# Projections and attention fused batch by batch, queries and keys kept in SBUF, logits of four heads by four row groups

## Chip, cores and metric

The kernel runs on one core of one Trainium2 chip. The metric is the device time of one execution in microseconds (us). The engines are PE (TensorE, with PEld for its weight loads), DVE (VectorE), ACT (ScalarE), POOL (GpSimd) and SP (SyncE, which issues DMAs).

## The reference, cut to what matters

Everything is float32. There are 8 batches of 256 rows of 512 elements, 16 heads of 32.

```
h = layernorm(x)                                  # (8, 256, 512)
q = rms_norm(h @ w_q.T + b_q, g_q)                # 16 heads x 32
k = rms_norm(ctx @ w_k_img.T + b_k_img, g_k_img)  # ctx: 256 rows a batch
v = ctx @ w_v_img.T + b_v_img
x = x + softmax(q k^T / sqrt(32)) v @ w_o.T + b_o
h2 = layernorm(x)
logits = h2 @ router_weight.T + router_bias       # 8 experts, top 2
x = x + sum over the 2 experts of weight * (act(h2 @ gate_up) @ down + bias)
```

The reference takes the first 257 context tokens as image tokens. The context has 256, so the text branch of the attention is empty, and the image branch is all there is.

## The kernel before

Each float32 operand that goes through a fast matmul (type fp32r) is split into a high part (a rounded copy, by ACT) and a low part (the rest, by DVE or POOL). A product is three matmuls, high by high, high by low and low by high; `three` issues them for four chunks of 128 contraction rows, so one projection unit is 12 matmuls of 128x512.

Every engine has its own instruction stream, written by a loop over steps `s`, and waits on semaphores. What stands in which step is set by hand (`unit_at`, `peak_at`, `probs_at`, `values_at`, `route_at`). The work falls into three stages.

1. Projections, `project` (`L350` to `L352`): per batch six units (queries, keys, values, two halves of 128 rows each), whose results are normalised, transposed on PE (`turn`, `L357`) and split again. `store_heads` writes the transposed queries and keys to HBM (`qs`, `ks`), head by head, and the values to `vs`.
2. Attention. `stack` on SP reads queries and keys back (`qst`, `kst`) so that high and low parts lie on top of each other in 96 partitions: then one matmul with 96 contraction rows makes all three products of a head. `peak` (`L399`, two matmuls a head) makes the logits whose row maximum DVE reduces (`mx`, `L690`); `send_max` (`L410`) transposes the maxima and a DMA puts them into partition 96 of `qst`; `probs` (`L422`) makes the logits again, transposed, less the maximum; ACT takes the exponential (`pt`, `L997`); `values` (`L437`) multiplies four heads at once by four column groups of 32, with the values and with ones for the sum; DVE inverts the sum (`rec`, `L846`) and divides (`of`). The peaks of batch b+1 are made beside the probabilities of batch b. There are three banks of PSUM for peaks and two for probabilities, and `qst` and `kst` are held three times over.
3. `out_project`, the second layernorm, the router, the choice of two experts and the sorting of rows by expert (`route_at`, `place`, `tiles`), interleaved with attention; and then 23 tiles of 256 rows through the experts (`gate_up` `L566` to `L568`, `down`), each with its weights fetched by an indirect DMA and split.

The matmul of the attention before:

```
e.matmul(bank[k][:, t * 256:(t + 1) * 256], qst[i][0:96, h, t * 128:(t + 1) * 128],
         kst[i][0:96, h, :], start=True, stop=True)
```

`values` in both kernels, four column groups `j`:

```
done = e.matmul(bank[4][32 * j:32 * j + 32, half_ * 256:half_ * 256 + 256], lhs,
                pt[(4 * v + j) % 6][:, t * 256:(t + 1) * 256], start=t == 0, stop=t == 1)
```

## Time and profile before

| what | us |
|---|---|
| median of 3 runs (lowest, highest) | 994.84 (993.12, 1002.89) |
| the profiled execution, its own time | 1001.03 |
| its span, first to last instruction | 999.2 |
| mean granted TensorE clock (1 is 2.4 GHz, 0.5 is 1.2 GHz) | 0.906 |
| busy in the span: PE, DVE, ACT, POOL | 834.2, 708.3, 459.8, 316.5 |

The page gives busy time by engine, a strip of 40 slices, the DMA queues, the chain of work that ended last, and groups of equal instructions. Busy time of PE counts overlapping records once and includes the latency of each matmul, so the pace of matmuls is read from their starts in the timeline.

### The profile page before, as it was taken

The numbers are of one execution on the slowest core, as the hardware profiler recorded it, in microseconds if no ns is written. First come the engines' busy times: TensorE is split into PE (matmuls) and PEld (weight loads), VectorE is DVE, ScalarE is ACT, GpSimd is POOL, SyncE is SP. The second block draws the span as 40 slices with busy tenths as digits, with TensorE's granted clock in tenths as the row PEclk, the third lists the DMA queues.
The fourth block names the chain that finished last, engine by engine and source line by source line (L and its number), as shares of the span: only waits on it lengthen the run. The fifth ranks groups of instructions, "written<-read, shape, count | busy, mean of one in ns | idle before, by whom it ended". The sixth has DMA issues, their size and how long they took to land.

```text
span 999.2 us, 15387 instructions
## 1 busy us (share of the span) xinstructions
PE 834.2 (83%) x5737; PEld 710.2 (71%) x5737; DVE 708.3 (71%) x1461; ACT 459.8 (46%) x788; POOL 316.5 (32%) x304
## 2 busy tenths in 40 slices
PE   5999996668874657868872489999999999999995
PEld 4788885556653536546542389999999999999994
DVE  5887773646854655757654389888988989988872
ACT  4333331133531323333321276776767767677661
POOL 0111110331212132213232534545445354453512
PEclk9999998768996978978885599999999999999997
DMA  9445657696596959755413747778678687786820
GB/s 363 142 169 170 225 154 191 166 285 157 131 55 149 84 138 127 110 113 55 58 51 35 259 173 243 242 221 256 194 241 244 216 255 211 236 246 205 258 55 0
DMA packets 44844, 171.92 MB, mean 172 GB/s; under 512 B 10054, under 2 KB 10566, under 8 KB 33892
## 3 DMA queue, kind: packets, MB, share of 16 engines
q1 hardware_dynamic: 23428, 77.81, 35.2%
q0 software_dynamic: 21328, 93.15, 31.0%
q8 instruction: 45, 0.74, 0.4%
q14 instruction: 27, 0.22, 0.1%
q10 hardware_dynamic: 16, 0.01, 0.0%
HBM read 132.89 MB, written 41.57 MB: 175 GB/s over the span
## 4 chain that ended last, share of the span: by engine, by line
PE 67%; DMA 13%; DVE 10%; issue 4%; ACT 2%; SPq 2%; POOL 0%; POOLq 0%; DVEq 0%
PE bank L350 10%; PE bank L351 10%; PE bank L352 10%; DMA kst<-ks 9%; PE bank L566 9%; PE bank L568 9%; PE bank L567 9%; PE bank L437 5%; PE bank L357 4%; DVE rec L846 3%; DVE mx L690 2%; PE bank L399 2%; PE bank L422 1%; DMA ks<-qtl 1%; DMA slot<-cmt,si 1%
## 5 line engine op out<-in xcount | busy, mean ns | idle before, releaser
L566 PE MATMUL bank<-xh,eh 128*128 128x256 f32 x736 | 211.0, 287 | 5.0 <-issue 3.6
L568 PE MATMUL bank<-xh,el 128*128 128x256 f32 x736 | 209.0, 284 | 0.0
L567 PE MATMUL bank<-xl,eh 128*128 128x256 f32 x736 | 209.0, 284 | 0.0
L887 DVE TENSOR_TENSOR el<-raw,eh 128x2048 fp32r<-128x2048 f32 x69 | 158.6, 2299 | 11.1 <-ACT eh L1069 11.1
L690 DVE TENSOR_REDUCE mx<-bank 128x2 f32<-128x512 f32 x128 | 83.8, 668 | 89.1 <-PE bank L399 89.0
L566 PEld LDWEIGHTS bank<-xh,eh 128*128 128x128 f32 x736 | 141.7, 193 | 7.3 <-issue 3.8
L567 PEld LDWEIGHTS bank<-xl,eh 128*128 128x128 f32 x736 | 141.8, 193 | 1.8
L568 PEld LDWEIGHTS bank<-xh,el 128*128 128x128 f32 x736 | 141.5, 192 | 0.0
L1069 ACT ACTIVATE eh<-raw 128x2048 fp32r<-128x2048 f32 x69 | 131.8, 1910 | 21.1 <-DMA out<-ob 18.6
L997 ACT ACTIVATE pt<-bank 128x512 f32<-128x512 f32 x128 | 74.1, 588 | 139.6 <-PE bank L422 132.3
L399 PE MATMUL bank<-kst,qst 96*128 96x256 f32 x256 | 64.5, 343 | 57.1 <-DMA kst<-ks 53.9
L399 PEld LDWEIGHTS bank<-kst,qst 96*128 96x128 f32 x256 | 46.7, 222 | 69.6 <-DMA kst<-ks 55.2
L1084 ACT ACTIVATE up<-bank,gb 128x256 f32<-128x256 f32 x92 | 43.7, 475 | 106.2 <-DVE ga L910 106.2
L1224 POOL DMA_INDIRECT out<-ys,ti x46 | 81.1, 1762 | 33.0 <-ACT ys L1098 20.1
L846 DVE RECIPROCAL rec<-bank 128x128 f32<-128x128 f32 x64 | 60.5, 949 | 36.1 <-PE bank L437 29.7
L350 PE MATMUL bank<-eh,ah 128*128 128x512 f32 x184 | 73.8, 401 | 3.1 <-DVE al L924 3.1
L352 PE MATMUL bank<-eh,al 128*128 128x512 f32 x184 | 73.4, 399 | 0.0
L351 PE MATMUL bank<-el,ah 128*128 128x512 f32 x184 | 73.4, 399 | 0.0
L422 PE MATMUL bank<-qst,kst 97*128 97x256 f32 x256 | 59.3, 318 | 12.4 <-ACT pt L997 4.8
L910 DVE TENSOR_SCALAR ga<-bank,gb 128x256 f32<-128x256 f32 x92 | 44.1, 480 | 28.3 <-PE bank L568 22.5
L1175 POOL TENSOR_TENSOR ol<-of,oh 128x256 fp32r<-128x256 f32 x30 | 22.0, 732 | 132.8 <-ACT oh L1006 132.8
L979 ACT ACTIVATE sqj<-pf 128x512 f32<-128x512 f32 x32 | 20.2, 632 | 93.3 <-DVE pf L680 93.3
(184 smaller groups left out, 1792.3 us busy)
## 6 DMA issues: line engine op xcount, KB each, us to landing
qst<-qs SPq DMA_DIRECT2D x24, 512.0 KB
kst<-ks SPq DMA_DIRECT2D x24, 512.0 KB
hb<-hr SPq DMA_DIRECT2D x16, 260.0 KB, 2.1
xt<-in_x SPq DMA_DIRECT2D x8, 512.0 KB, 5.4
wraw<-in_w SPq DMA_DIRECT2D x4, 1024.0 KB, 6.3
cr<-in_ctxT SPq DMA_DIRECT2D x8, 512.0 KB, 6.3
qs<-qth SPq DMA_DIRECT2D x32, 128.0 KB, 2.8
qs<-qtl SPq DMA_DIRECT2D x32, 128.0 KB, 2.7
```

The lines of the kernel that those rows point to most:

```text
L350: e.matmul(o, lh[c], rh[c], start=c == 0, stop=False)
L351: e.matmul(o, lh[c], rl[c], start=False, stop=False)
L352: done = e.matmul(o, ll[c], rh[c], start=False, stop=c == n - 1)
L399: done = e.matmul(bank[k][:, t * 256:(t + 1) * 256], qst[i][0:96, h, t * 128:(t + 1) * 128], kst[i][0:96, h, :], start=True, stop=True)
L566: e.matmul(o, lh, xh[p][:, c, :], start=c == 0, stop=False)
L567: e.matmul(o, lh, xl[p][:, c, :], start=False, stop=False)
L568: done = e.matmul(o, ll, xh[p][:, c, :], start=False, stop=c == C - 1)
L690: e.tensor_reduce(mx[b % 2][:, :, n], bank[peak_bank(b, n)][:].rearrange("p (t n) -> p t n", t=2), AX, ALU.max).then_inc(up_, 1)
L846: own.done(e.reciprocal(rec[:, 128 * a:128 * a + 128], bank[4][:, 256 + 128 * a:384 + 128 * a]))
L887: e.tensor_tensor(wl[p][:, part, :], raw[part][:, 0:GW], wh[p][:, part, :].bitcast(F32), ALU.subtract).then_inc(S_(f"e_lo{part}"), 1)
L1069: e.activation(wh[p][:, part, :], raw[part][:, 0:GW], ACT.Copy).then_inc(S_(f"e_hi{part}"), 1)
L1224: e.indirect_dma_start(out, bass.IndirectOffsetOnAxis(ap=ti[:, 2 * i + r:2 * i + r + 1], axis=0), ys[r][:], None, bounds_check=T - 1, oob_ ...
```

## The change

The stages 1 and 2 become one loop. A batch has a period of 24 steps (`PERIOD`); every function has a fixed offset from the batch's start, and in one period the engines project batch b, do the attention of batch b-1 and route batch b-2. Queries and keys are no longer written to HBM and read back: their high and low parts stay where the transposes leave them, with head j of group g in partitions 32j to 32j+31. `peak` and `probs` take four heads at once: each of the three products is a matmul of 32 contraction rows in one of four row groups, and the four heads write four banks (`quad`). One reduction by DVE then covers the four banks (128x2048), and so does one exponential. The maxima reach the logits by a fourth product, with a selecting matrix `sel` and a copy `nm` of the transposed maxima, in place of partition 96 and its DMA. There is one `quad` for peaks and probabilities together, one bank (6) for all transposes of a batch, handed on in a fixed order (`turn_bank`), two banks for all projections and routing, and one buffer for the normalised row block `hn`, the context and the attention's output. The scaling of the layernorm and the copy of the values move from DVE to ACT, the low part of the context from DVE to POOL. The keys' gain is multiplied into the queries', and the values' bias is multiplied through the output matrix once (`fold_bias`) instead of being added to each value. The experts' stage is not touched.

```diff
-    return h4 * 4 + cb
+
+UNITS = (("k", 0), ("q", 0), ("k", 1), ("q", 1), ("v", 0), ("v", 1))
+UNIT_AT = (0, 3, 6, 9, 12, 15)
+TURN_AT = (7, 10, 13, 16)
+PEAK_AT = tuple(18 + 4 * g for g in range(4))
+PROB_AT = tuple(24 + 4 * g for g in range(4))
+VALUE_AT = tuple(26 + 4 * g for g in range(4))
+OUT_AT = (42, 45)
+ROUTER_AT = 52
+LAST = PERIOD * B + 70
+
+
+def due(s, offset):
+
+    b, rest = divmod(s - offset, PERIOD)
+    return b if rest == 0 and 0 <= b < B else None
+
+
+def due_next(s, offset):
+
+    b = due(s, offset)
+    return b + 1 if b is not None and b + 1 < B else None
+
+
+
+TURN = [("x", 0, 0), ("x", 0, 1)]
+for _s in range(LAST):
+    for _i in range(4):
+        if due(_s, TURN_AT[_i]) is not None:
+            TURN.append(("h", due(_s, TURN_AT[_i]), _i))
+    for _t in range(2):
+        if due_next(_s, 18 + 2 * _t) is not None:
+            TURN.append(("x", due_next(_s, 18 + 2 * _t), _t))
+    for _g in range(4):
+        if due(_s, PEAK_AT[_g] + 3) is not None:
+            TURN.append(("m", due(_s, PEAK_AT[_g] + 3), _g))
+    for _t in range(2):
+        if due(_s, 47 + 3 * _t) is not None:
...
+            def turn_bank(n):
+
+                P.wait_ge(S_("turn_dve"), by_dve(n))
+                P.wait_ge(S_("turn_act"), by_act(n))
+
...
-            def peak(b, n):
-                i = b % 3
-                k = peak_bank(b, n)
-                P.wait_ge(S_(f"d_st{i}"), 96 * (b // 3 + 1))
-                if b == 0 and n < 9:
...
+
+                if i < 2:
+                    P.wait_ge(S_("resid"), 2 * (b - 2) + i + 1)
+                elif i == 2:
+                    P.wait_ge(S_("chosen"), b - 1)
+                elif i == 3:
+                    P.wait_ge(S_("counted"), b - 1)
+                elif i == 4:
...
+            def peak(b, g):
+
+                kh, qh = (kqh[i][b % 2] for i in range(2))
+                kl, ql = (kql[i][b % 2] for i in range(2))
+                P.wait_ge(S_("turn_dve"), by_dve(TURN_OF["h", b, 3] + 1))
+                P.wait_ge(S_("peak_out"), 4 * b + g)
+                P.wait_ge(S_("prob"), 4 * b + max(0, g - 1))
+                for t in range(2):
+                    for m, (l, r) in enumerate(((qh, kh), (qh, kl), (ql, kh))):
+                        for j in range(4):
+                            p = slice(32 * j, 32 * j + 32)
+                            done = e.matmul(quad[:, j, t * 256:(t + 1) * 256], l[p, g, t * 128:(t + 1) * 128], r[p, g, :],
+                                            start=m == 0, stop=m == 2)
+                done.then_inc(S_("peak"), 1)
+
+            def turn_max(b, g):
+                P.wait_ge(S_("peak_out"), 4 * b + g + 1)
+                turn_bank(TURN_OF["m", b, g])
+                turn(bank[6], mx[:].rearrange("p t n -> p (t n)"), 2).then_inc(S_("turned"), 1)
+
+            def probs(b, g):
+
+                kh, qh = (kqh[i][b % 2] for i in range(2))
+                kl, ql = (kql[i][b % 2] for i in range(2))
+                n = TURN_OF["m", b, g]
+                P.wait_ge(S_("turn_act"), by_act(n + 1))
+                P.wait_ge(S_("sel_set"), 1)
+                P.wait_ge(S_("peak_out"), 4 * b + min(4, g + 2))
+                P.wait_ge(S_("prob"), 4 * b + g)
+                for t in range(2):
+                    for m, (l, r) in enumerate(((kh, qh), (kh, ql), (kl, qh))):
+                        for j in range(4):
+                            p = slice(32 * j, 32 * j + 32)
+                            e.matmul(quad[:, j, t * 256:(t + 1) * 256], l[p, g, t * 128:(t + 1) * 128], r[p, g, :],
+                                     start=m == 0, stop=False)
+                    for j in range(4):
+                        p = slice(32 * j, 32 * j + 32)
+                        done = e.matmul(quad[:, j, t * 256:(t + 1) * 256], sel[p, g, :], nm[g % 2][p, :], start=False, stop=True)
                 done.then_inc(S_("logit"), 1)
 
             def values(b, g):
...
+            def reduce_peak(b, g):
+                n = 4 * b + g
+                P.wait_ge(S_("peak"), n + 1)
+                if n:
+                    P.wait_ge(S_("turned"), TURN_OF["m", (n - 1) // 4, (n - 1) % 4] + 1)
                 else:
-                    P.wait_ge(S_("peak"), NH * b + n - 9 + 1)
-                    up_ = S_("peak_out")
-                P.wait_ge(S_("max_turned"), 2 * (b - 1))
-                e.tensor_reduce(mx[b % 2][:, :, n], bank[peak_bank(b, n)][:].rearrange("p (t n) -> p t n", t=2),
-                                AX, ALU.max).then_inc(up_, 1)
+                    P.wait_ge(S_("dve_own"), 1)
+                e.tensor_reduce(mx[:].rearrange("p t (j k) -> p j t k", k=32)[:, :, :, g], quad[:].rearrange("p j (t n) -> p j t n", t=2),
+                                AX, ALU.max, negate=True).then_inc(S_("peak_out"), 1)
...
-            def stack(b, n):
-                i = b % 3
-                if b == 0:
...
-                else:
-                    P.wait_ge(S_("value"), 4 * (b - 3) + 4)
-                if n == 6:
-                    load_values(b)
-                    return
-                kind, q = divmod(n, 3)
-                dst, src = ((qst, qs), (kst, ks))[kind]
-                plane = ((0, 0, 1), (0, 1, 0))[kind][q]
-                P.wait_ge(S_(f"d_s{kind}"), 128 * (b + 1))
-                e.dma_start(dst[i][32 * q:32 * q + 32, :, :].bitcast(F32).rearrange("p h n -> p (h n)"), src[b][plane]
-                            ).then_inc(S_(f"d_st{i}"), 16)
-
...
+            def norm_scale(b, t):
+                P.wait_ge(S_("ln_shift"), b + 1)
+                P.wait_ge(S_("turned"), TURN_OF["x", b, t - 1] + 1 if t else TURN_OF["x", b - 1, 1] + 1 if b else 0)
+                e.activation(hn[:], xt[:, t, :], ACT.Identity, scale=rs[:, t:t + 1], bias=sh[:, t:t + 1]).then_inc(S_("ln_out"), 1)
+
...
+            def value_copy(b, t):
+                P.wait_ge(S_("proj"), 6 * b + 5 + t)
+                P.wait_ge(S_("value"), 4 * (b - 1))
+                e.activation(vt[b % 2][:, t * D:(t + 1) * D], bank[4 + t], ACT.Copy).then_inc(S_("v_out"), 1)
+
+            def max_copy(b, g):
+                P.wait_ge(S_("turned"), TURN_OF["m", b, g] + 1)
+                P.wait_ge(S_("logit"), 4 * b + g - 1)
+                e.activation(nm[g % 2][:], bank[6][:, 0:256], ACT.Copy).then_inc(S_("turn_act"), 1)
+
+            def probs(b, g):
+                v = 4 * b + g
+                P.wait_ge(S_("logit"), v + 1)
+                P.wait_ge(S_("value"), v - 1)
+                P.wait_ge(S_("w_lo"), 4)
+                P.wait_ge(S_("bv_wo"), 1)
+                e.activation(pt[v % 2][:].rearrange("p j n -> p (j n)"), quad[:].rearrange("p j n -> p (j n)"), ACT.Exp,
+                             scale=SCALE).then_inc(S_("prob"), 1)
...
+            def row_copy(b, t):
+                P.wait_ge(S_("turned"), TURN_OF["r", b, t] + 1)
+                P.wait_ge(S_("logits"), b)
+                e.activation(h2t[t][:], bank[6], ACT.Copy).then_inc(S_("h2t"), 1)
+                P.wait_ge(S_("h2t"), 2 * b + t + 1)
+                e.sem_inc(S_("turn_act"), 1)
...
+                if due_next(s, 17) is not None:
+                    context_high(due_next(s, 17))
+                for g in range(4):
+                    if due(s, PEAK_AT[g] + 3) is not None:
+                        max_copy(due(s, PEAK_AT[g] + 3), g)
+                for g in range(4):
+                    if due(s, PROB_AT[g]) is not None:
+                        probs(due(s, PROB_AT[g]), g)
+                    if due(s, VALUE_AT[g] + 3) is not None:
+                        out_high(due(s, VALUE_AT[g] + 3), g)
+                for t in range(2):
+                    if due(s, OUT_AT[t] + 4) is not None:
+                        normalise(due(s, OUT_AT[t] + 4), t)
+                    if due(s, 48 + 3 * t) is not None:
+                        row_copy(due(s, 48 + 3 * t), t)
+                if due(s, 54) is not None:
+                    P.wait_ge(S_("gap"), due(s, 54) + 1)
                     e.activation(ee[:], dd[:], ACT.Exp).then_inc(S_("gap_exp"), 1)
-                if route_at(s, 13) is not None:
-                    b = route_at(s, 13)
+                if due(s, 59) is not None:
+                    b = due(s, 59)
                     P.wait_ge(S_("sc_turned"), b + 1)
                     P.wait_ge(S_("biased"), 2 * b)
```

`due(s, n)` is the batch whose offset is n at step s. The other waits of `project` name what the routing of batch b-2 must have finished, since it shares the banks 4 and 5.

On PE the row of the attention before, at the end of the projections, goes head by head, peaks and probabilities in turn in banks of their own:

```order
L399 MATMUL bank<-kst,qst 128x256 [waits peak_out,d_st1]
L399 MATMUL bank<-kst,qst 128x256
L422 MATMUL bank<-qst,kst 128x256 [waits ones_row,d_m0]
L422 MATMUL bank<-qst,kst 128x256
L399 MATMUL bank<-kst,qst 128x256 [waits peak_out]
L399 MATMUL bank<-kst,qst 128x256
L422 MATMUL bank<-qst,kst 128x256 x2
```

On PE of the changed kernel, in the middle of a period, from group 2 of batch b-1 on (`sc` are scores of the routing):

```order
L375 MATMUL quad<-qh,kh 128x256 [waits peak_out]
...
L287 MATMUL bank<-wh,hth 128x512 [waits counted]
...
L294 MATMUL bank<-ident,mx 128x128 [waits turn_dve]
L294 MATMUL bank<-ident,mx 128x128
L294 MATMUL bank<-ident,pf 128x128 [waits turn_act,normed]
L294 MATMUL bank<-ident,pf 128x128 x3
L394 MATMUL bank<-pt,vt 32x256 [waits divided,prob]
L394 MATMUL bank<-pt,vt 32x256 x7
L394 MATMUL bank<-pt,onef 32x256 x8
L451 MATMUL bank<-ident,sc 24x128 [waits kq_out,score3]
L451 MATMUL bank<-ident,sc 24x128
L287 MATMUL bank<-wh,cth 128x512 [waits s3t]
```

Projections, attention and routing now stand in one row, and a projection waits for a count of the routing (`counted`).

On ACT before, in the attention, exponentials of single heads stand between the short copies:

```order
L997 ACTIVATE pt<-bank 128x512 [waits logit]
L1017 ACTIVATE h2t<-bank 128x512 [waits logits,hr_turned]
L997 ACTIVATE pt<-bank 128x512 [waits logit]
L1017 ACTIVATE h2t<-bank 128x512 [waits logits,hr_turned]
L997 ACTIVATE pt<-bank 128x512 [waits value,logit]
```

On ACT of the changed kernel, from the end of batch b's projections to the first exponentials of the next period:

```order
L952 ACTIVATE qh<-bank 128x4x128 [waits turned]
L926 ACTIVATE hn<-xt,sh,rs 128x512 [waits ln_shift]
L958 ACTIVATE vt<-bank 128x512 [waits proj]
L941 ACTIVATE cth<-cr 128x1024 [waits d_c]
L979 ACTIVATE oh<-of 128x256 [waits divided]
...
L971 ACTIVATE pt<-quad 128x2048 [waits value,logit]
L991 ACTIVATE h2t<-bank 128x512 [waits logits,turned]
L963 ACTIVATE nm<-bank 128x256 [waits h2t,turned]
L986 ACTIVATE hr<-xb,nmb,rsb 128x512 [waits d_hr1,shift2]
```

The copy `oh`, for which the output projection waits, stands behind a head, a layernorm row block, a value block and the context; the copy `h2t`, which empties the transposes' bank, stands behind a 128x2048 exponential.

On DVE of the changed kernel, between the last peaks of a batch and `counted` (the second row of `run`):

```order
L661 TENSOR_REDUCE mx<-quad 128x4x2 [waits turned,peak]
L668 RECIPROCAL rec<-bank 128x128 [waits divided,value]
L651 TENSOR_TENSOR kl<-bank,kh 128x4x128 [waits logit,turn_hi]
L629 TENSOR_TENSOR pf<-bank,bi 128x512 [waits proj]
L668 RECIPROCAL rec<-bank 128x128
L674 TENSOR_TENSOR of<-bank,rec 128x256 [waits o_lo,dve_own]
L740 TENSOR_TENSOR pos<-bank,run 128x16 [waits ranked]
L743 TENSOR_TENSOR run<-bank,run 128x8 [waits dve_own]
```

Before, the same row of DVE had reductions of single heads and no projection between them:

```order
L690 TENSOR_REDUCE mx<-bank 128x2 [waits peak]
L846 RECIPROCAL rec<-bank 128x128
L690 TENSOR_REDUCE mx<-bank 128x2 [waits peak]
L853 TENSOR_TENSOR of<-bank,rec 128x256 [waits o_lo_pool,dve_own]
L757 TENSOR_TENSOR pos<-bank,run 128x16 [waits ranked]
L760 TENSOR_TENSOR run<-bank,run 128x8 [waits dve_own]
```

## Rows read from the trace of the kernel before

**Rows 1.** Two stages: busy us of PE, PEld, DVE, ACT, POOL, granted clock, DMA.

```profile
0.00:150.00 150.00, 136.97 (x661) 112.17 (x662) 110.55 (x208) 56.88 (x109) 20.08 (x39) 1.00 0.61 204
...
220.00:517.00 297.00, 219.09 (x1848) 158.51 (x1841) 188.97 (x484) 101.43 (x205) 71.71 (x83) 0.84 0.69 106
```

**Rows 2.** The chain that ended last, in order of time: start, us, what.

```profile
287.13 23.78 DMA kst<-ks
...
388.16 11.17 DMA kst<-ks
```

**Rows 3.** The same chain: router of 128 rows, two peaks, two calls of `values`.

```profile
258.33 0.79 PE bank L466 x8
...
333.56 0.24 PE bank L399 x2
...
334.03 1.86 PE bank L437 x32
...
359.84 3.62 PE bank L437 x32
```

**Rows 4.** Timeline of PE in the projections, the last two at four transposes.

```profile
80.42 0.39 PE L351 MATMUL bank<-wl,cth 128*128 128x512 f32 x1
80.65 0.40 PE L352 MATMUL bank<-wh,ctl 128*128 128x512 f32 x1
...
81.59 0.60 PE L357 MATMUL bank<-ident,pf 128*128 128x128 f32 x4
81.94 0.48 PE L350 MATMUL bank<-wh,cth 128*128 128x512 f32 x1
```

**Rows 5.** Timeline of PE at an output projection, the idle time ahead in brackets.

```profile
456.27 0.77 PE L350 MATMUL bank<-wohi,oh 128*128 128x512 f32 x1 [2.16 <-DVE ob L773]
456.83 0.63 PE L351 MATMUL bank<-wolo,oh 128*128 128x512 f32 x1
457.26 0.63 PE L352 MATMUL bank<-wohi,ol 128*128 128x512 f32 x1
```

**Rows 6.** Timeline of weight loads, in `values` (four column groups) and in the experts.

```profile
313.40 0.20 PEld L437 LDWEIGHTS bank<-pt,vb 128*32 128x32 f32 x4 [0.23 <-issue]
...
700.09 0.19 PEld L568 LDWEIGHTS bank<-xh,el 128*128 128x128 f32 x1
700.20 0.19 PEld L566 LDWEIGHTS bank<-xh,eh 128*128 128x128 f32 x1
```

**Rows 7.** Groups on DVE: busy us, mean ns of one, idle time ahead.

```profile
L690 DVE TENSOR_REDUCE mx<-bank 128x2 f32<-128x512 f32 x110 | 72.0, 669 | 76.4 <-PE bank L399 76.2
L846 DVE RECIPROCAL rec<-bank 128x128 f32<-128x128 f32 x44 | 41.8, 950 | 26.3 <-PE bank L437 19.9 <-remote 6.4
...
L657 DVE TENSOR_TENSOR qtl<-bank,qth 128x512 fp32r<-128x512 f32 x32 | 22.0, 688 | 21.9 <-ACT qth L974 21.9
...
L887 DVE TENSOR_TENSOR el<-raw,eh 128x2048 fp32r<-128x2048 f32 x69 | 158.6, 2299 | 11.1 <-ACT eh L1069 11.1
```

**Rows 8.** Groups on ACT.

```profile
L997 ACT ACTIVATE pt<-bank 128x512 f32<-128x512 f32 x94 | 54.3, 589 | 106.1 <-PE bank L422 98.8 <-issue 7.1
...
L1006 ACT ACTIVATE oh<-of 128x256 fp32r<-128x256 f32 x22 | 9.2, 417 | 31.0 <-DVE of L853 25.9 <-issue 5.1
L1012 ACT ACTIVATE hr<-xb,nmb,rsb 128x512 f32<-128x512 f32 x10 | 8.2, 815 | 2.7 <-DVE nmb L708 2.6
...
L967 ACT ACTIVATE cth<-cr 128x1024 fp32r<-128x1024 f32 x4 | 4.2, 1042 | 0.0
```

**Rows 9.** A group on POOL.

```profile
L1175 POOL TENSOR_TENSOR ol<-of,oh 128x256 fp32r<-128x256 f32 x22 | 16.1, 733 | 101.5 <-ACT oh L1006 101.5
```

**Rows 10.** Waits: who for whom, us in total, times, longest.

```profile
PEld bank L437 <- issue: 20.4, 62, 1.3
```

**Rows 11.** Timeline of PE: first projection and last batch's output projection.

```profile
12.68 0.80 PE L350 MATMUL bank<-wh,qst 128*128 128x512 f32 x1 [2.78 <-DVE qst L627]
...
516.71 0.76 PE L350 MATMUL bank<-wohi,oh 128*128 128x512 f32 x1 [1.10 <-DVE ob L773]
```

More of the change, by code:

```diff
@@ L21 @@
 HD = 32
+PERIOD = 24
 C = 4
@@ L142, with by_dve, by_act @@
+TURN_OF = {k: n for n, k in enumerate(TURN)}
+BY_DVE = [k[0] in "hx" for k in TURN]
+def by_dve(n):
+    return sum(BY_DVE[:n])
+def by_act(n):
+    return n - by_dve(n)
 class Program:
@@ L1055, in scalar @@
[L1055 to L1060 removed]
+                    e.activation(s3t[:], bank[4][0:24, 0:256], ACT.Copy).then_inc(S_("s3t"), 1)
             def split_high(i, part):
@@ L1361, in sync @@
+            e.dma_start(slot.rearrange("(p n) o -> p (n o)", p=128), skips).then_inc(S_("d_slot"), 16)
+            for s in range(LAST):
+                if due(s, 20) is not None and due(s, 20) + 2 < B:
+                    load_context(due(s, 20) + 2)
+                    load_x(due(s, 20) + 2)
+                if due(s, 21) is not None:
+                    load_residual(due(s, 21))
+                if due(s, 57) is not None:
+                    b = due(s, 57)
                     for t in range(2):
@@ L1439 @@
         "in_cst": cst,
+        "in_sel": sel,
         "in_cm": cm,
```

1068 lines of the change are left out of this document (435 added, 633 removed).

## Prediction, made before the changed kernel was run

> **What bounds the kernel now.** I read the stages first, then the chain of work that ended last, then the timeline and the groups. In the first 150 us PE is the bound: 137 us busy at full clock. From 220 to 517 us it is busy 219 of 297 us at a granted clock of 0.84 [rows 1]. The chain says where the gaps are: PE waits for the stacked keys to come back from HBM, 23.78 us at one batch, 11.17 at another [rows 2] (the chain has six such pieces, a batch each). The last batch's output projection starts at 516.71 us and the first projection at 12.68 [rows 11], so the eight batches take 504 us, 63 each. What comes after 516.71, 482.5 us to the end of the span, the change leaves as it is but for a few instructions in another order.
>
> So the change removes the wait that the profile shows. The question is what one period of the new loop costs. I work it out from PE's own work and from the stops between the engines.
>
> **PE's work in a period.** Matmuls of 512 columns follow each other in 0.23 us [rows 4], so a unit of 12 takes 2.77. Six projection units and two output units: 22.2. Ten sets of four transposes at about 0.4 (0.35 to the next matmul's start, 0.60 with the latency [rows 4]): 4. Four calls of values at 1.86 [rows 3]: 7.4. The router, twice 0.79 [rows 3]: 1.6. A peak or probability matmul of 256 columns takes 0.12 at full clock [rows 3]. In the change a peak of four heads is 2x3 such slots if the four row groups run side by side, 0.71 us; the probabilities 2x4 slots, 0.95. Four of each: 6.6. Ranks, scores and biases: 1. The sum is 43 us. The same sum for before is 44 (64 slots of 0.12 are 7.7). The change therefore saves PE almost nothing; it can win only by the waits.
>
> **What it moves on the other engines.** DVE gives up the layernorm's scaling, the values' bias and the context's low part, and reduces 4x2048 columns where it reduced 16x512. One 2048-column pass is between 2.27 (0.669 less a fixed 0.135, four times, plus the fixed part; the subtraction of 2048 columns takes 2.299) and four times 0.669 [rows 7]; I take 2.3, the nearest form. DVE's work per period is then some 43 us: as much as PE's. An exponential of 2048 columns is between 1.9 and four times 0.589 [rows 8]; I take 1.9. ACT has 25 us and POOL 16 a period. None of the four is full. But each quad is written by PE, read by DVE or ACT and written again, all four heads at once, with one quad for both uses and one bank for all transposes. Before, there were five banks for these and a head was 0.67 of DVE and 0.59 of ACT.
>
> **The stops in one period.** I follow the queues with the durations above, starting when PE has issued the last value unit.
> - Output projection. ACT has to copy the last head (0.6, after PE's transposes), scale the row block (0.82), copy the values (0.6) and the context (1.04), then `oh` (0.42), and POOL subtracts (0.73) [rows 8, 9]. With the handovers 5.0 us, against 0.7 of PE work: a stop of 4.3.
> - Maxima of group 0: behind DVE's reduction, residual and row block: 1.5; the transposed rows, then, 0.7.
> - Maxima of group 1: bank 6 is emptied by `h2t`, which stands on ACT behind the exponential of group 0: 2.7; and 1.4 more for the next row block.
> - The third unit behind `chosen`: 0.8. Probabilities of group 2 behind a reduction: 1.9.
> - The fourth unit behind `counted`: DVE has after the reduction two reciprocals (0.95), a low part (0.69), a bias (0.69), a division (0.4) and `pos`, `run`: 4.2 us [rows 7], of which PE covers 0.95 with the probabilities: 3.3.
> - Transposes behind `nm` 0.6; fifth unit behind `s3t` 1.4; values of group 3 behind their exponential 1.5; small ones 0.9.
> They add to 21, and the period to 64 us at full clock. All stops are in series on PE: hardly any of its work hides another's.
>
> **The sum.** Start to the end of batch 0's units: 42.5 (PE's row begins with the two layernorm transposes, and DVE's with the first weight and constants: the first unit can begin at about 18, against 12.68; six units are 16.6, `fold_bias` 3.4, waits for weights 4.5). The first period has no output projection and no routing: 34 of PE work and 13 of the stops, 47. Six full ones: 384. From there to the last output projection, with no projection units (24 of PE work) but all of the attention's hand-overs (23): 47. Together 520.5, against 516.7 before: +4.
>
> Two terms come on top. The clock: before, a gap of 2.16 us is followed by matmuls 0.43 apart, half clock [rows 5]; a call of values takes 3.62 in place of 1.86 [rows 3]; and the stage's mean of 0.84 means about a third of the time at 1.2 GHz [rows 1]. The new loop has the same busy share (43 of 64) and gaps of 1.4 to 4.3 us. Each us at half clock loses half of the share that PE works in it, about a third of a us. A tenth of the time at half clock costs 2 us a period, a third 7; I take 4, near the lower middle because the long DMA waits are gone: +30 over 7.5 periods. The change of row groups: before, entering the column groups of `values` shows 0.33 us a time as "issue" [rows 10]; the new loop has 16 more such edges, so 0 to 5 us a period, much of it inside stops; I take 1: +8.
>
> So the profiled span goes from 999.2 to about 1041, +42; the profiled execution took 1001.03 in all, 1.8 beyond its span, and stands 6 above the median of 994.84, so on the median +42 is 1037.
>
> The Trainium skill bears on the edges and the groups. "TensorEngine Tiling (Array Packing)", section Key Properties, says that a change of tiling mode drains the engine; that speaks for the upper end of the last term, and no row of before shows row groups. Its section PSUM Bottleneck says that after a fourfold speedup of TensorE the emptying of PSUM may be the bound: here it is, since the time PE saves goes into waits for DVE and ACT. "TensorE: Matmul & The Clock Gate", Part 3, gives 3.07 times for four row groups of 512 columns: by that, an estimate, the 6.6 us would be 8.6, and the total 12 higher.
>
> **The rivals.**
> - *The row groups don't run side by side* (the change doesn't do what it says). Four column groups do: their four loads of 32 columns together take 0.20 [rows 6]. But full loads of 128 columns come 0.11 to 0.12 apart in the experts [rows 6], and the change has one load of 128 columns for every matmul of 256. If loads share one path, each group of four takes 0.47 in place of 0.12: 20 us a period more on PE, of which 15 are not inside a stop. Eight times that is +119: 1155. For it: no row shows loads of 128 columns overlapping. Against it: the column groups, whose loads could have been in series and are not. By the page just named, loads into another row group overlap with work in progress; that is against this rival.
> - *The engines run ahead of each other, and the stops halve* (faster). It needs ACT's `h2t` and `oh` and DVE's `run` to be early, that is the previous period's backlog to be gone. DVE has 43 us of work in 64, so it has room. Period 53: 42.5 + 42 + 318 + 45 = 447, with 25 for clock and edges 472: -45, so 950. It decides at a period of about 59, clock included: below that the change wins, above it loses.
> - *The clock stays high and the edges cost nothing*: 998, no change.
>
> **How the numbers follow.** Forecast, slower by the stops: 0.60 (1005 to 1080). Row groups in series: 0.12 (1110 to 1160). Stops halved: 0.19 (930 to 985). No change: 0.09 (about 995). The predicted time is the likeliest one's, 1037. The range leaves out the serial case and the fast half of the faster one: 965 to 1110. 1% is about what a measurement of this kernel can tell from none. Slower by over 1%: 0.60 + 0.12 = 0.72, less a little for the forecast's low edge, 0.71; faster 0.20; within 1% 0.09.
>
> **What the changed profile would show.** Waits for DMA `kst<-ks` gone, and in their place PE's output projection waiting for POOL's `ol`, about 4 us, 7 times; the unit behind DVE's `run` about 3, and the maxima's transposes behind ACT's `h2t`. Four peaks' starts nearly together and 0.12 from one group to the next (0.47 if the rival holds). DVE's reduction 2.3, exponential 1.9. A clock of 0.8 to 0.9 from 40 to 550 us, the last output projection at about 558, and 482 us after it as before. The prediction is wrong if the period is under 59, or if the tail moves.

## The result and the profile after

The changed kernel takes 1078.34 us in the median (1076.15 to 1085.99), the kernel before 994.45 in the same runs (990.62 to 1002.89): a ratio of 1.0849, 95% interval 1.0812 to 1.0887, so 8.5% or 84 us slower. I had forecast 1037, +42, with a range of 965 to 1110.

The page and the groups of the profile after; the first rows answer to [rows 7] and [rows 8].

```profile
PE 874.1 (81%) x7057; PEld 715.5 (66%) x7057; DVE 697.1 (65%) x1343; ACT 473.3 (44%) x740; POOL 326.9 (30%) x303
...
L971 ACT ACTIVATE pt<-quad 128x2048 f32<-128x2048 f32 x32 | 59.9, 1873 | 141.1 <-PE quad L379 141.1
L661 DVE TENSOR_REDUCE mx<-quad 128x8 f32<-128x2048 f32 x32 | 73.3, 2291 | 58.0 <-PE quad L353 56.5
```

One reduction of 2048 columns takes 2.29 us and one exponential 1.87, as I took them. The stages of the profile after (from the first projection to batch 0's output projection, six periods to that of batch 6, the last stretch to that of batch 7, the way to the first expert matmul, the experts), and then one period alone; the columns are those of [rows 1]:

```profile
18.80:106.73 87.93, 70.33 (x554) 50.51 (x552) 50.50 (x73) 33.38 (x52) 14.31 (x17) 0.88 0.14 44
106.73:535.80 429.07, 329.46 (x3078) 235.64 (x3078) 236.46 (x485) 132.99 (x220) 94.97 (x101) 0.88 0.12 35
535.80:593.16 57.36, 38.90 (x418) 25.25 (x418) 26.88 (x57) 13.32 (x18) 10.25 (x11) 0.76 0.08 28
593.16:645.90 52.74, 16.87 (x66) 12.60 (x66) 21.06 (x74) 8.41 (x10) 16.71 (x15) 0.56 0.39 99
645.90:1078.30 432.40, 416.69 (x2936) 390.03 (x2936) 355.67 (x639) 278.81 (x434) 187.18 (x154) 0.98 0.66 208
```

```profile
248.80:322.40 73.60, 56.53 (x513) 40.29 (x513) 39.60 (x82) 22.45 (x37) 16.03 (x18) 0.87 0.11 34
```

Six periods take 429.1 us, 71.5 each, where before eight batches took 63 each. The last output projection starts at 593.16, where it started at 516.71 [rows 11]: 76.5 of the profiled difference (1078.3 against 999.2) arise there, and the tail has 485.1 in place of 482.5.

The loads `kst<-ks` of [rows 2] are gone from the chain. In their place stand short waits between engines. TensorE's waits from 100 to 550 us in the profile after (who for whom, us in total, times, longest):

```profile
PE bank L287 <- POOL ol L1149: 24.8, 7, 5.0
PE bank L294 <- ACTq L993: 15.1, 6, 2.5
PE bank L287 <- DVE run L743: 13.6, 6, 2.4
PE bank L294 <- DVE htl L593: 11.5, 11, 2.8
PE quad L375 <- DVE mx L661: 10.9, 7, 1.7
PE bank L294 <- ACT hr L986: 10.1, 12, 1.7
PE bank L287 <- issue: 9.2, 5, 2.2
PE bank L394 <- ACT pt L971: 4.9, 5, 1.0
```

The last of several engines that a stop waits for is named. There is one of each kind in a period: the output projection behind `ol`, the maxima's transposes behind `h2t` (L993 is its release of bank 6), the fourth unit behind `run`, the probabilities behind the reduction, the fifth unit behind `s3t` (the "issue" row, about 2 a time). In the period 248.8 to 322.4 the stops add up to 17.0 us, the rest of its 73.6 is PE's 56.5 (it is the longest of the six; in the mean of the six the stops are 16.6 and PE's busy time 54.9).

### The profile page after: what moved, and what is told of

The parts are those of the page before. It is cut to its first block, busy times and chain, and to the rows that moved or that the text cites. A ratio compares the mean times of both kernels' runs of the same rounds, so it can differ in the third digit from the quotient of the medians.

```text
span 1078.3 us, 17590 instructions
## 1 busy us (share of the span) xinstructions
PE 874.1 (81%) x7057; PEld 715.5 (66%) x7057; DVE 697.1 (65%) x1343; ACT 473.3 (44%) x740; POOL 326.9 (30%) x303
## 4 chain that ended last, share of the span: by engine, by line
PE 70%; DVE 10%; issue 8%; ACT 8%; DMA 2%; POOL 1%; another core or an unknown queue 1%; POOLq 0%; SPq 0%; DVEq 0%; ACTq 0%
PE bank L287 10%; PE bank L289 9%; PE bank L288 9%; PE quad L536 8%; PE quad L535 8%; PE quad L537 8%; PE bank L394 6%; PE bank L294 5%; PE quad L375 2%; DVE mx L661 2%; ACT pt L971 2%; PE bank L429 2%; PE quad L353 2%; DVE rec L668 1%; ACT hr L986 1%
## 5 line engine op out<-in xcount | busy, mean ns | idle before, releaser
L535 PE MATMUL quad<-xh,eh 128*128 128x256 f32 x736 | 210.4, 286 | 5.2 <-issue 3.7
L536 PE MATMUL quad<-xl,eh 128*128 128x256 f32 x736 | 209.5, 285 | 0.0
L537 PE MATMUL quad<-xh,el 128*128 128x256 f32 x736 | 208.3, 283 | 0.0
L860 DVE TENSOR_TENSOR el<-raw,eh 128x2048 fp32r<-128x2048 f32 x69 | 158.5, 2298 | 10.6 <-ACT eh L1052 10.6
L535 PEld LDWEIGHTS quad<-xh,eh 128*128 128x128 f32 x736 | 140.6, 191 | 7.7 <-issue 3.9
L536 PEld LDWEIGHTS quad<-xl,eh 128*128 128x128 f32 x736 | 140.8, 191 | 1.8
L537 PEld LDWEIGHTS quad<-xh,el 128*128 128x128 f32 x736 | 140.0, 190 | 0.0
L971 ACT ACTIVATE pt<-quad 128x2048 f32<-128x2048 f32 x32 | 59.9, 1873 | 141.1 <-PE quad L379 141.1
L661 DVE TENSOR_REDUCE mx<-quad 128x8 f32<-128x2048 f32 x32 | 73.3, 2291 | 58.0 <-PE quad L353 56.5
L1194 POOL DMA_INDIRECT out<-ys,ti x46 | 79.8, 1735 | 31.6 <-ACT ys L1081 18.8
L668 DVE RECIPROCAL rec<-bank 128x128 f32<-128x128 f32 x64 | 58.9, 942 | 20.8 <-PE bank L394 17.8
L287 PE MATMUL bank<-wh,cth 128*128 128x512 f32 x128 | 56.9, 444 | 10.1 <-issue 9.2
L883 DVE TENSOR_SCALAR ga<-quad,gb 128x256 f32<-128x256 f32 x92 | 44.2, 480 | 28.3 <-PE quad L537 24.2
L394 PE MATMUL bank<-pt,vt 128*32 128x256 f32 x512 | 42.9, 463 | 13.3 <-ACT pt L971 12.3
```

Of the source, the lines that this page charges most:

```text
L287: e.matmul(o, lh[c], rh[c], start=c == 0, stop=False)
L394: done = e.matmul(bank[7][32 * j:32 * j + 32, half_ * 256:half_ * 256 + 256], lhs, pt[v % 2][:, j, t * 256:(t + 1) * 256], start=t == 0, s ...
L535: e.matmul(o, lh, xh[p][:, c, :], start=c == 0, stop=False)
L536: e.matmul(o, lh, xl[p][:, c, :], start=False, stop=False)
L537: done = e.matmul(o, ll, xh[p][:, c, :], start=False, stop=c == C - 1)
L661: e.tensor_reduce(mx[:].rearrange("p t (j k) -> p j t k", k=32)[:, :, :, g], quad[:].rearrange("p j (t n) -> p j t n", t=2), AX, ALU.max, ...
```

## The experiments

All ratios are to the kernel before on the same chip, so the gain of an experiment is its ratio less 1.0849, times 995 us. That difference is uncertain by 6 to 9 us. One doubt comes on top. The changed kernel itself was not run on the experiments' chips, and the kernel before took 998 to 1008 us there, against 994 beside the changed kernel. If what made the kernel before longer there doesn't touch the fused loop, every gain is 5 to 15 us smaller than stated. No run settles it, so the table at the end of this section gives both, and the lengths of the periods, which need no ratio.

### Are the stops in series?

**rows_first.** ScalarE's row blocks and row copies go ahead of the exponentials, and TensorE turns a row block behind the quad's work:

```diff
+                for t in range(2):
+                    if due(s, OUT_AT[t] + 4) is not None: normalise(...)
+                    if due(s, 48 + 3 * t) is not None: row_copy(...)
                 for g in range(4):
                     if due(s, PROB_AT[g]) is not None:
```

> The changed kernel with another order on two engines: ScalarE makes the row blocks and their turned copies (h2t) ahead of the exponentials of the same step, and TensorE turns the row block after the quad's matmuls of that step. Theory (stops in series): the wait behind h2t (15.1 us in 6, 2.5 each) goes and the one behind hr (1.2 each) shrinks, and since nothing else runs on TensorE in them, nearly all comes back: 2.5 to 3.5 a period, 18 to 25 us in all, 1054 to 1060. Rival (the stop is only moved: the next buffer, the quad or bank 6, is late as well): within 5 us of 1078.

1.0585 (1.0535 to 1.0636): -26 us. The waits for L993 (15.1) are gone and those for `hr` fell from 10.1 to 3.4, but most of this comes back as a wait for the exponential, 20.7 where it was 4.9. Over the six periods the stops fell by 12 us and PE's busy time by 7:

```profile
PE bank L394 <- ACT pt L971: 20.7, 13, 4.6
...
PE bank L294 <- ACT hr L986: 3.4, 7, 1.8
```

**oh_early.** `out_high` of group 3 directly behind the heads' copy, ahead of `norm_scale`, `value_copy` and `context_high`.

> The changed kernel with ScalarE's copy oh of the last head group put ahead of the layernorm block hn, the value copy and the context's copy, which stand before it now. Theory (stops in series): the output projection's stop (24.8 us in 7, 3.5 each) shrinks by what ScalarE does first, 0.8 + 0.6 + 1.05 less an overlap, about 2.0 a period: 12 to 16 us in all, 1063 to 1066. Rival (the delayed hn, or the context's low part on GpSimd, takes the wait's place): within 4 us of 1078.

1.0745 (1.0682 to 1.0807): -10 us, below the 12 to 16 of the theory, but within the uncertainty of it. The wait for `ol` fell from 24.8 to 4.2, but the bias of `add_base` ends just behind it on VectorE and took part of its place:

```profile
PE bank L287 <- DVE xb L754: 8.4, 5, 1.7
PE bank L287 <- POOL ol L1151: 4.2, 2, 2.4
```

**place_early.** `place(b)` directly behind `reduce_peak` of group 3.

> The changed kernel with VectorE's place (pos, run: what releases bank 5 for the fourth unit) put right behind the reduction of group 3 instead of behind two reciprocals, a low part, a bias and a division. Theory (stops in series): the stop before the fourth unit (13.6 us in 6, 2.4 each) goes but for some tenths: 2.1 a period, 12 to 15 us in all, about 1065. Rival (VectorE's total work sets the end of the period, and an order changes nothing of it): within 4 us of 1078.

1.0747 (1.0696 to 1.0798): -10 us. `run` is gone from TensorE's waits. The unit that stood behind it, and that now starts directly behind the probabilities, still pays for what came before: it starts at half clock. The direction is that of the theory, its size was too large (12 to 15). With an uncertainty of 6, neither this -10 nor that of oh_early is far from its rival's 4.

**reordered.** The three together.

> The changed kernel with the three orders of rows_first, oh_early and place_early together. By the ratios to the kernel before, they brought 26, 10 and 10 us alone. Theory (the stops are in series on TensorE, and each is a wait of its own): the gains add, -46: about 1032, periods of about 65. Rival (taking one stop away makes the next buffer late, so that two of the gains are the same microseconds): 1040 to 1050. In both the fused kernel stays behind the 995 of the kernel before; 995 or less would mean that the stops were more than their own length.

1.0195 (1.0120 to 1.0269): -65 us, more than the 46 of the three alone (the 19 between them are uncertain by some 14). One period of it, and its six periods, columns as above:

```profile
297.99:361.76 63.77, 51.18 (x514) 37.44 (x514) 39.73 (x82) 22.73 (x39) 16.02 (x17) 0.95 0.14 43
103.43:486.15 382.72, 309.04 (x3079) 225.23 (x3079) 236.43 (x485) 134.39 (x222) 95.20 (x101) 0.94 0.12 39
```

Against the period above the stops fell by 4.4 us, from 17.0 to 12.6, and PE's busy time by 5.3 with the same matmuls (x513, x514), because the granted clock rose from 0.87 to 0.95. Over the six periods it is 26 us of stops and 20 of busy time. So the clock gave nearly as much as the stops themselves. DVE's and ACT's busy times are the same to 0.3 us: neither total sets the period.

**half_reduce.** The reduction reads half of the keys (`[:, :, :, 0:128]`).

> The changed kernel with the maxima taken over half of each head's keys (the other half left out of the reduction only), so that VectorE's reduction is half as long, 1.2 for 2.3 us, four times a period. Theory (VectorE counts only where TensorE stands behind it: probabilities behind the reduction 1.7, the fourth unit behind run 2.4, maxima behind a reduction 1.1): 2 to 3 us a period with the clock's share, 1055 to 1063. Rival (VectorE's work as a whole paces the loop): 4.6 a period, 1041 or less. Second rival (other waits end at the same time): within 5 us of 1078.

1.0617 (1.0566 to 1.0668): -23 us, the upper end of the theory's range, and well short of the rival; 4.6 less of VectorE's work a period would have been 37. Only the places where TensorE stands behind the reduction count: the wait for `mx` fell from 10.9 to 3.8, that for `htl` from 11.5 to 3.6. The trace shows less than the ratio: the six periods are 0.5 us shorter in the mean (71.0), since PE's busy time grew by 1.0 while the stops fell by 1.5, and 8 us are saved only behind them, in the last stretch before the last output projection (49.3 for 57.4, at a clock of 0.90 for 0.76). That the stops behind the reduction are worth 2 to 3 us a period is therefore not shown.

### Do the four row groups run side by side?

**group_by_group.** In `peak` and `probs`:

```diff
-                    for m, (l, r) in enumerate(((qh, kh), (qh, kl), (ql, kh))):
-                        for j in range(4):
+                    for j in range(4):
+                        for m, (l, r) in enumerate(((qh, kh), (qh, kl), (ql, kh))):
```

> The changed kernel with the two inner loops of peak and probs exchanged: the three products of one head follow each other in one row group before the next head's, the same matmuls in number and shape. If the four row groups run side by side only when neighbours in the queue go to different groups (what the timeline shows: four starts within some ns, 0.115 us from one four to the next), each four slots become three or four times as many: 9 to 12 slots where 3 stood. That is 0.7 to 1.05 us a half, 1.4 to 2.1 a call, eight calls a period: +11 to +16 a period, +90 to +130 us in all, about 1190. Rival (TensorE's own overlap of loads and matmuls does the same in any order, or these matmuls lie inside stops anyway): under +20.

1.0903 (1.0837 to 1.0969): +5 us, no more than the uncertainty. The rival held, and the trace says why. A peak's timeline in the changed kernel, and then in this one (start, us; four records a row):

```profile
254.94 0.39 PE L353 MATMUL quad<-kh,qh 32*128 32x256 f32 x4
255.16 0.29 PE L353 MATMUL quad<-kl,qh 32*128 32x256 f32 x4
255.28 0.29 PE L353 MATMUL quad<-kh,ql 32*128 32x256 f32 x4
255.40 0.28 PE L353 MATMUL quad<-kh,qh 32*128 32x256 f32 x4
```

```profile
261.44 0.41 PE L353 MATMUL quad<-kh,qh 32*128 32x256 f32 x4
261.67 0.30 PE L353 MATMUL quad<-kl,qh 32*128 32x256 f32 x4
261.79 0.30 PE L353 MATMUL quad<-kh,ql 32*128 32x256 f32 x4
261.91 0.30 PE L353 MATMUL quad<-kh,qh 32*128 32x256 f32 x4
```

In the queue of group_by_group the three products of head 0 stand first, then those of head 1. In its trace the four heads' first products start within 30 ns, ahead of head 0's second: TensorE ran the row groups side by side in either order of its queue; here the fourth head's first product stands nine places behind the first head's. The loop order therefore couldn't tell what the row groups are worth, and I needed one_group.

**one_group.** `p = slice(0, 32)` in place of `slice(32 * j, 32 * j + 32)` in `peak` and `probs`, so that all four heads of a group are computed from the rows of the first.

> The changed kernel with all four heads of a group computed from the first row group (rows 0 to 31 of the stacked keys and queries), so that the logits and maxima are four times those of one head; the same number of matmuls. Exchanging the loops (group_by_group) changed nothing, since TensorE took the four row groups side by side in either order; here it can't. Theory (the row groups give a full factor of four): 12 slots of 0.117 us in place of 3 a half of a peak and 16 in place of 4 in the probabilities, 4.9 us more for a peak and its probabilities together, 19.6 a period; a part lies in stops and a part is given back by the clock, as I had priced the serial case: +90 to +157 us, 1170 to 1235. Rival (the slots lie inside the stops, since the quad waits for VectorE and ScalarE anyway): under +60.

1.3082 (1.3002 to 1.3162): +222 us, above my range. Its peak, and one period of it:

```profile
294.76 0.74 PE L353 MATMUL quad<-kh,qh 32*128 32x256 f32 x4
295.34 0.64 PE L353 MATMUL quad<-kl,qh 32*128 32x256 f32 x4
295.82 0.64 PE L353 MATMUL quad<-kh,ql 32*128 32x256 f32 x4
296.30 0.64 PE L353 MATMUL quad<-kh,qh 32*128 32x256 f32 x4
```

```profile
338.69:438.96 100.27, 86.34 (x514) 68.25 (x514) 39.82 (x82) 22.67 (x37) 15.96 (x18) 0.78 0.08 27
```

Four matmuls take 0.48 us where they took 0.12, the full factor of four. Of the 28 us that a period grows, 19.6 are these slots at full clock. The stops shrank by only 3 (to 13.9 from 17.0), and the rest, some 11, goes with the clock, which fell from 0.87 to 0.78 though PE was busy for 86 of 100 us. So little of the attention's matmuls lies inside stops, and the row groups are worth more than I had priced.

The Trainium skill, "TensorE: Matmul & The Clock Gate", Part 3, The mechanism, says that loads into another row group are pulled ahead but that matmuls start in strict order. The loads agree: in group_by_group those of the second products start at 261.55, ahead of their matmuls at 261.67 and beside the first products. The starts of group_by_group don't agree, and the measurement decides. Its 3.07 times is for four row groups of 512 columns, which no run here has; at 256 columns 0.48 to 0.12 is four times.

### What was the removed wait worth?

**before_no_reload.** The kernel before, with this in `stack`, and `peak` waiting for the first load of each buffer only, so that batches 3 to 7 are computed from queries and keys of the first three:

```diff
+                if b >= 3:
+                    return
                 P.wait_ge(S_(f"d_s{kind}"), 128 * (b + 1))
```

> The kernel before with the loads of the stacked keys and queries left out for batches 3 to 7, which are computed from the keys and queries of batches 0 to 2 in the same three buffers; projections, their stores and the values' loads stay. It prices the wait that the change removes. TensorE waited 53.9 us in 7 for these loads, 40 of it in the last five batches by the chain's pieces. If that wait is all that the loads cost: 950 to 960, with the clock's share 940. If another wait stands behind it (VectorE's head by head copies, the maxima's own transfers): 975 or more.

0.9631 (0.9572 to 0.9690): -37 us, in the range of the first theory. TensorE's wait for these loads fell from 53.9 us in 7 to 20.8 in 3:

```profile
PE bank L399 <- DMA kst<-ks: 20.8, 3, 9.3
```

33 us of waiting gone gave 37. Scaled to all 53.9, the wait that the change removes is worth about 60 us (an estimate, in proportion). The change lost 84, so by the same estimate its new loop costs about 144 that the old one didn't.

### The clock

**filled.** `fill(bank[4], 12)` ahead of the wait for `ol`, and `fill(bank[7], 8)` ahead of `turn_max` of group 1:

```diff
+            def fill(o, n):
+                for _ in range(n):
+                    e.matmul(o, WH[3][:, 0:128], WH[3][:, 0:D], start=True, stop=True)
```

> The changed kernel with matmuls that compute nothing put into two of TensorE's stops: 12 of 512 columns into bank 4 ahead of the first output projection of a batch (2.8 us at full clock, in a stop of 3.5) and 8 into bank 7 ahead of the maxima's transposes of group 1 (1.8 us in a stop of 2.5). Theory (a good part of the excess over my sum is the clock, which falls after such a stop): the half clock behind these two stops goes, 2 to 3 us a period, 1055 to 1065. Rival (the clock falls for the other stops all the same, or the filling runs over the stop's end): 1076 to 1095, and the granted clock of 150 to 550 us as before or only the filled stretches longer.

1.0846 (1.0782 to 1.0910): unchanged. The clock did what the theory says at the filled place. An output projection in the changed kernel behind its stop, and the same in filled:

```profile
322.41 0.50 PE L287 MATMUL bank<-wh,oh 128*128 128x512 f32 x1 [3.50 <-POOL ol L1149]
322.75 0.43 PE L288 MATMUL bank<-wl,oh 128*128 128x512 f32 x1
322.97 0.63 PE L289 MATMUL bank<-wh,ol 128*128 128x512 f32 x1
```

```profile
319.46 3.02 PE L411 MATMUL bank<-wh 128*128 128x512 f32 x12 [1.58 <-DVE xb L763]
322.31 0.39 PE L287 MATMUL bank<-wh,oh 128*128 128x512 f32 x1
322.54 0.40 PE L288 MATMUL bank<-wl,oh 128*128 128x512 f32 x1
```

From the third matmul on 0.43 apart (half clock) in the one, 0.23 in the other. But the filling could begin only 1.6 us into the stop, behind `add_base`, and ran over its end (`ol` was ready at 321.34, the output projection started at 322.31), which took back what the clock gave. In the mean of the six periods the stops fell by 3.0 us and PE's busy time grew by 4.5, with the filling in it. As a measure of the clock's cost it is inconclusive.

**refilled.** reordered, with TensorE's own work moved into the stops that were left:

```diff
-UNIT_AT = (0, 3, 6, 9, 12, 15)
-TURN_AT = (7, 10, 13, 16)
+UNIT_AT = (0, 2, 6, 9, 12, 15)
+TURN_AT = (7, 10, 12, 16)
```

with unit 4 called behind the quad's work of its step, `turn_norm` ahead of `out_project`, and `add_base` at the head of VectorE's step.

> reordered with TensorE's own work moved into the stops that were left in it (in one period of its trace: 4.6 or 3.4 us before the output projection behind the bias and GpSimd, 2.3 before the fifth unit, 1.6 and 1.0 before values behind an exponential, 1.7 behind a reduction): the second unit goes between the probabilities of group 0 and the peak of group 2, the fifth behind the probabilities of group 3, the layernorm's first transposes ahead of the output projection, the third set of heads' transposes one step earlier, and VectorE's bias (add_base) ahead of the other work of its step. Theory (the stops set the period, and with them the clock): 5 to 8 of some 12 us of stops go, half a us of clock with each: periods of 56 to 59, 970 to 990, faster than the kernel before. Rival (the chain through the one quad, four times peak, reduction, probabilities and exponential, has become the bound: twice 4 handovers of 2 to 2.5 us and 7 us of matmuls are under 30, so I don't expect it; or VectorE's 40 us): 1015 to 1028.

1.0308 (1.0266 to 1.0349): 11 us behind reordered, neither theory nor rival. One period, and the stretch in it where the clock fell:

```profile
301.72:370.32 68.60, 57.56 (x515) 42.56 (x514) 39.74 (x82) 22.67 (x38) 15.56 (x17) 0.85 0.11 40
```

```profile
324.82 0.66 PE L294 MATMUL bank<-ident,hr 128*128 128x128 f32 x4
327.29 0.58 PE L375 MATMUL quad<-qh,kh 32*128 32x256 f32 x4 [1.82 <-DVE mx L663]
...
329.29 3.58 PE L429 MATMUL bank<-rw,h2t 128*128 128x8 f32 x16
332.73 0.67 PE L294 MATMUL bank<-ident,mx 128*128 128x128 f32 x2
333.14 0.79 PE L287 MATMUL bank<-wh,cth 128*128 128x512 f32 x1
333.73 0.63 PE L288 MATMUL bank<-wl,cth 128*128 128x512 f32 x1
```

The stops are shorter than in reordered (11.0 against 12.6) but the busy time is 6.4 longer, at a clock of 0.85 against 0.95; in the mean of the six periods 1.6 less of stops and 4.2 more of busy time. With no unit between them, transposes, a stop, the probabilities and the router follow each other; the router takes 3.58 at half clock (1.95 in the changed kernel) and the unit behind it starts at half clock too.

**refilled_b** puts the second unit back, **refilled_c** the layernorm's transposes as well.

> refilled with its second unit put back to where it stood (between the values of group 0 and the probabilities of group 1); the fifth unit, the layernorm's transposes, the heads' transposes and the bias stay moved. In refilled the stops fell (TensorE's waits of 100 to 550 us from some 90 to some 65) but the clock of 150 to 500 us fell from 0.95 to 0.88, and the time rose by 11: with no unit between them, transposes, a stop of 1.8, the probabilities and the router's matmuls of 8 columns followed each other for 8 us, the router took 3.6 at half clock, and the unit behind it ran at half clock. Theory (the clock is lost where TensorE has little work for several us, so the place of a stop counts as much as its length): the clock comes back to 0.94 or more and the shorter stops show, periods of 58 to 61: 985 to 1010, near the kernel before. Rival (the moved fifth unit, bias and layernorm transposes cost the clock too): 1025 to 1040.

> refilled_b with the layernorm's transposes where they stood too, behind the output projection: only the fifth unit, the third heads' transposes and the bias are moved. It tells what the transposes ahead of the output projection are worth. Theory (that stop ends with GpSimd's ol in both, and the transposes only fill it): 3 to 8 us above refilled_b. Rival (in refilled_b they delay the output projection, since bank 6 and hn come late: refilled waited 12 us in 6 for htl and 7 in 4 for ql): level with refilled_b or up to 10 below.

1.0171 (1.0117 to 1.0226) and 1.0137 (1.0096 to 1.0177). The clock of 150 to 500 us came back from 0.88 to 0.93 in both, not to reordered's 0.95; the mean periods are 63.1 and 62.6, reordered's 63.8. refilled_b differs from refilled by the place of the second unit alone and is 14 us faster, so that place was the cause of refilled's loss; the moved transposes are worth nothing or cost a little (the intervals overlap). The hoped-for 58 to 61 didn't come: TensorE still waits 15 to 17 us each for `mx` and `pt`. refilled_c has the lowest ratio of the fused versions, 14 us behind the kernel before and 71 ahead of the change, but the intervals of reordered, refilled_b and refilled_c overlap.

All versions side by side. The gain is against the changed kernel, by the ratio and by the times as they stand. The other columns are means of a version's six periods, from output projection to output projection, in us, with the granted clock.

| version | gain by ratio | by the times | period | stops | PE busy | clock |
|---|---|---|---|---|---|---|
| the change | 0 | 0 | 71.5 | 16.6 | 54.9 | 0.88 |
| rows_first | 26 | 21 | 68.4 | 14.6 | 53.8 | 0.89 |
| oh_early | 10 | 5 | 70.2 | 15.7 | 54.5 | 0.89 |
| place_early | 10 | 5 | 70.8 | 15.2 | 55.6 | 0.88 |
| half_reduce | 23 | 10 | 71.0 | 15.1 | 55.9 | 0.87 |
| reordered | 65 | 50 | 63.8 | 12.3 | 51.5 | 0.94 |
| filled | 0 | -13 | 73.0 | 13.6 | 59.4 | 0.89 |
| refilled | 54 | 39 | 66.3 | 10.6 | 55.7 | 0.88 |
| refilled_b | 68 | 56 | 63.1 | 10.3 | 52.8 | 0.92 |
| refilled_c | 71 | 58 | 62.6 | 10.3 | 52.2 | 0.94 |
| group_by_group | -5 | -13 | 73.8 | 16.8 | 57.0 | 0.85 |
| one_group | -222 | -238 | 99.2 | 12.7 | 86.4 | 0.77 |

## Why the prediction was right in direction and half the size

- **What goes, and what comes in its place: right.** The DMA wait went. I had read its pieces in the chain (23.78 and 11.17 us) as PE's wait; PE stood still for at most 12.9 at a time, 53.9 in all. Each named stop but one stands in the trace about where I put it: `ol` 3.5 (I said 4.3), `h2t` 2.5 and the row block 1.2 (2.7 and 1.4), `mx` 1.7 (1.9), `run` 2.4 (3.3), `s3t` 2.2 (1.4), the maxima of group 0 1.1 (1.5). The stop behind `chosen` (0.8) doesn't appear. Sum 17.0 against 21. rows_first, oh_early and place_early shortened three of them and gained 26, 10 and 10 (21, 5 and 5 by the times as they stand), and together 65 (50), which is what stops in series would do.
- **PE's own work: too low.** I had 43 and 1 for the edges. The same 514 matmuls keep PE busy for 56.5 us at a clock of 0.87, 51.2 at 0.95 (reordered) and 57.6 at 0.85 (refilled). A clock of 0.87 means 26% of the 73.6 us at half clock. By the first two, a microsecond at half clock costs 0.42, and the work at full clock is 48.5; by the means of the versions in the table 48 to 49 (an estimate). A part of what is missing is at the edges of the row groups. At full clock, a call of `probs` between a projection unit and the transposes of the maxima:

```profile
61.01 0.40 PE L289 MATMUL bank<-wh,ctl 128*128 128x512 f32 x1
61.34 0.39 PE L375 MATMUL quad<-qh,kh 32*128 32x256 f32 x4
61.56 0.29 PE L375 MATMUL quad<-ql,kh 32*128 32x256 f32 x4
...
62.26 0.29 PE L379 MATMUL quad<-nm,sel 32*128 32x256 f32 x4
62.48 0.44 PE L294 MATMUL bank<-ident,mx 128*128 128x128 f32 x2
```

  The first set starts 0.33 behind the unit's last matmul (0.23 inside a unit), the second 0.22 behind the first (0.12 further on), and what follows the last set 0.22 behind it. That is about 0.3 us a call and 2.4 for the eight calls of a period, where I had taken 1. The Trainium skill, "TensorEngine Tiling (Array Packing)", Key Properties, names a drain of the engine for a change of tiling mode; whether these tenths are that drain no run shows.
- **The clock: too low as well.** I allowed +30 for the whole loop (4 a period, "near the lower middle because the long DMA waits are gone"). From 18.8 to 593.2 the clock was 0.88, 0.88 and 0.76, so the half clock held for 24, 24 and 48% of the stages: 21 + 103 + 28 = 152 us. At 0.42 each that is some 64. A period had 17 us at half clock; my 4 meant 12 of them at a third of a microsecond each. The premise was wrong too. The long DMA waits are gone, but over its eight batches the kernel before had the same clock as the new loop, so neither many short gaps nor a few long ones did better here:

```profile
12.68:516.71 504.03, 398.38 (x2727) 304.42 (x2728) 326.56 (x736) 166.94 (x340) 107.34 (x128) 0.87 0.68 144
```

- **How the miss adds up.** I had the last output projection at 558.5, the trace has it at 593.2, 34.7 later. Of these 1 arises up to the end of batch 0's units, 12 in the first period (63.3 for the 51 that my terms give), 15 in the six full ones and 6 in the last. By term, as estimates from the working above: PE's own work with the edges +27, the clock +33, the stops -27. So the two terms that failed are the price of PE's own work and that of the clock, each by about 30 us, and stops that I took too long hid nearly as much. That the time came out inside my range owes something to this luck. The split between the first two is uncertain by some 10 us.
- **The tail: right.** +2.6 us.
- **The rivals.** Row groups in series: false, and underpriced (+119 against +222 of one_group). Stops halved: their order in the program, not the load of ScalarE and VectorE, kept the stops long. In refilled_b and refilled_c they are down to 10.3 a period, half of my 21, and the kernel is still no faster than before, since PE's busy time of 52 to 53 a period stands against the 44 and the share of the clock that I had. My deciding point was also mis-worked: by my walk (8 periods and 8.5 us are 516.7) it is 63.5 with the clock included; 59 is the period without clock and edges. The versions at 62.6 and 63.1 still lose, because their first period and last stretch are longer than the walk has them. The clock stays high: false, 0.88.

## What to carry to other kernels

A fused loop that hands one buffer from engine to engine pays every handover in series on the busiest engine; before fusing, walk one period and ask of each stop which instruction stands ahead of the releasing one in its engine's order, since moving three such pieces gave back 65 of the 84 us by the ratio, 50 by the times as they stand. Price the clock with the stops, and look at both after every move: over the six periods a microsecond of stop taken away brought 1.8 in reordered, 1.3 to 1.4 in refilled_b and refilled_c, and only 0.9 in refilled. And where small matmuls, a stop and transposes are neighbours, leave a large piece of work between them.

## What was unexpected of the hardware

- TensorE ran matmuls of four row groups side by side though the fourth stood nine places behind the first in its queue (four starts within 30 ns, the next four 0.23 us on, then 0.12 from four to four).
- The clock fell with PE 86% busy, to 0.78, where the logits used one row group in place of four, and to 0.85 where the stops were shorter than in a version that kept 0.95. Over the eight batches the kernel before, with waits of up to 12.9 us, and the changed one, with stops of up to 5, had the same 0.87.
